# A graph network kernel: node blocks in two halves with two sets of buffers, and the sort's transfers issued elsewhere

## The edit

Three things are changed. The 16 attribute transfers are issued by ScalarE in the first stage (countwin) rather than in the sort. In the sort, SyncE loads the weights of a whole group at once (104 loads, two buffers, rather than 416 in four), and issues five `copy_tiles` of four copies in every group, 2,080 copies in all; none follow the last group, and the rows past the last tile copy row 0 to spare space. In the node stages, each block is cut into a half of 4 tiles and one of 3; the halves' operations are given to VectorE in turn, one of each, and each engine serves one half after the other. The inputs, results and transposed tiles have two sets of buffers, so that a block's load waits for the block two before it, and so do its results for the stores. All functions that node stages call become generators in the same manner; two of them are shown.

```diff
...
     def __init__(self, eng, sem):
         self.eng, self.sem, self.start, self.n = eng, sem, 0, 0
-    def link(self, ins):
+    def mark(self, ins):
         ins.then_inc(self.sem, 1)
         self.n += 1
+    def settle(self):
         self.eng.wait_ge(self.sem, self.start + self.n)
+    def link(self, ins):
+        self.mark(ins)
+        self.settle()
...
+def by_pairs(eng, count, body):
+    pairs = count // 2
+    body(0, 0)
+    body(1, 1)
+    if pairs > 1:
+        with eng.Fori(1, pairs) as h:
+            body(h * 2, 0)
+            body(h * 2 + 1, 1)
+    if count % 2:
+        body(count - 1, 0)
...
-        self.tile_rec = dram("tile_rec", (TPC, RUN * 4), I32)
+        self.copies = -(-TPC // (STEP * G))
+        self.tile_rec = dram("tile_rec", (self.copies * G * STEP, RUN * 4), I32)
         self.place_rows = [dram(f"place_rows{w}", (TPC, P), BF16) for w in range(2)]
...
             @block.sync
             def _(sp):
                 sp.dma_start(rec[:].rearrange("p t c -> p (t c)"), m.args["rec_by_dst"]).then_inc(rec_in, 16)
+            @block.scalar
+            def _(act):
+                for j in range(CHUNKS):
+                    act.dma_start(m.attr_rows[:, j * m.F:(j + 1) * m.F].rearrange("f (g p) -> f g p", p=P),
+                                  m.args["edge_attr_50"].rearrange("f (g j p) -> f j g p", j=CHUNKS, p=P)[:, j]
+                                  ).then_inc(m.attr_moved, 16)
             @block.vector
             def _(dve):
...
-        weight = s.sb("weight", [P, SLOTS, STEP * H])
+        weight = s.sb("weight", [P, 2, CHUNKS * H])
...
-        row = s.sb("row", [1, m.TPC], I32)
-        row_in, copied = s.sem("row_in"), s.sem("copied")
+        row = s.sb("row", [1, m.copies * G * STEP], I32)
+        row_clear, row_in, copied = s.sem("row_clear"), s.sem("row_in"), s.sem("copied")
         rec_in, chain, spare, sent = s.sem("rec_in"), s.sem("chain"), s.sem("spare"), s.sems("sent", 2)
-        weight_in = s.sems("weight_in")
+        weight_in = s.sems("weight_in", 2)
         (hots_ready, rows_ready, hiT_ready, hiT_kept, looked_up, counted, next_ready, picked, places_ready,
...
-                def turn(g, first):
-                    for b in range(SLOTS):
-                        if not first:
-                            sp.wait_ge(weights_ready, (g - 1) * SLOTS + b + 1)
-                        sp.dma_start(weight[:, b],
-                                     m.args["edge_attr_8"][:, bass.ds((g * SLOTS + b) * (STEP * H), STEP * H)]
-                                     ).then_inc(weight_in[b], 16)
-                        copy_tiles(m, sp, row, g * SLOTS + b, copied)
-                sp.dma_start(row[:], m.tile_row.rearrange("t c -> c t")).then_inc(row_in, 16)
+                def turn(g, par, first, last):
+                    until(sp, weights_ready, g - 1)
+                    sp.dma_start(weight[:, par], m.args["edge_attr_8"][:, bass.ds(g * (CHUNKS * H), CHUNKS * H)]
+                                 ).then_inc(weight_in[par], 16)
+                    for n in range(m.copies):
+                        copy_tiles(m, sp, row, g * m.copies + n, copied)
+                sp.wait_ge(row_clear, 1)
+                sp.dma_start(row[:, 0:m.TPC], m.tile_row.rearrange("t c -> c t")).then_inc(row_in, 16)
                 sp.wait_ge(row_in, 16)
-                turns(sp, G, turn)
-                if m.TPC > T:
-                    with sp.Fori(T // STEP, m.TPC // STEP) as k:
-                        copy_tiles(m, sp, row, k, copied)
-                sp.wait_ge(copied, 16 * m.TPC)
+                pairs_ahead(sp, G, turn)
+                sp.wait_ge(copied, 16 * STEP * G * m.copies)
             @block.gpsimd
             def _(pool):
                 def turn(g, par, first, last):
-                    hold(pool, weights_ready, (g + 1) * SLOTS, spare)
+                    hold(pool, weights_ready, g + 1, spare)
                     hold(pool, places_ready, g + 1, spare)
                     for t in range(CHUNKS):
                         pool.indirect_dma_start(
...
             @block.scalar
             def _(act):
-                act.wait_ge(rec_in, 16)
-                for j in range(CHUNKS):
-                    act.dma_start(m.attr_rows[:, j * G * P:(j + 1) * G * P].rearrange("f (g p) -> f g p", p=P),
-                                  m.args["edge_attr_50"].rearrange("f (g j p) -> f j g p", j=CHUNKS, p=P)[:, j]
-                                  ).then_inc(m.attr_moved, 16)
                 def keep_hiT(b, k):
                     act.wait_ge(hiT_ready, k + 1)
...
                             keep_hiT(b + 1, k + 1)
                     until(act, sent[par], (g - par) * (8 * CHUNKS))
-                    for b in range(SLOTS):
-                        act.wait_ge(weight_in[b], (g + 1) * 16)
-                        act.activation(rec_out[:, par, b * STEP:(b + 1) * STEP, 2:SREC].bitcast(F32),
-                                       weight[:, b].rearrange("p (t c) -> p t c", c=H), ACT.Copy
-                                       ).then_inc(weights_ready, 1)
+                    act.wait_ge(weight_in[par], (g - par) * 8 + 16)
+                    act.activation(rec_out[:, par, :, 2:SREC].bitcast(F32),
+                                   weight[:, par].rearrange("p (t c) -> p t c", c=H), ACT.Copy).then_inc(weights_ready, 1)
                 pairs_ahead(act, G, turn)
...
                 ch = Chain(dve, chain)
+                dve.memset(row[:], 0).then_inc(row_clear, 1)
                 dve.wait_ge(rec_in, 16)
...
+def in_turn(one, other):
+    for _ in itertools.zip_longest(one, other):
+        pass
 def node_stage(m, name, steps, products, asks=(), weights=(), rows=(), features=None,
                turned_in=None, buffers=(), stores=(), also=(), acc=None):
-    nc, NB, NI, F, ps = m.nc, m.NB, m.NI, m.F, m.ps
+    nc, NB, NI, ps = m.nc, m.NB, m.NI, m.ps
+    HALF = (slice(0, min(4, NB)), slice(min(4, NB), NB))
     with stage(m, name) as s:
-        v = BlockView()
-        v.m, v.s, v.ps, v.NB = m, s, ps, NB
-        v.x = s.sb("x", [P, NB, D])
-        v.y = s.sb("y", [P, NB, D])
-        v.tmp = s.sb("tmp", [P, NB, D])
-        v.yT = s.sb("yT", [P, NB * P])
-        v.small = s.sb("small", [P, 2, NB])
-        v.row = [s.sb(f"row{n}", [P, r.shape[0]]) for n, r in enumerate(rows)]
-        v.w = [s.sb(f"w{n}", [P, w.shape[1]]) for n, w in enumerate(weights)]
-        v.buf = {n: s.sb(n, [P, NB, width]) for n, width in buffers}
-        v.buf["y"] = v.y
-        const_in, chain, spare, x_in, stored, block_done = (s.sem(n) for n in (
-            "const_in", "chain", "spare", "x_in", "stored", "block_done"))
-        given, made, asked, answered = (s.sem(n) for n in ("given", "made", "asked", "answered"))
-        pe_steps = list(products)
-        if acc is not None:
-            v.sums = s.sb("sums", [P, NB, acc.shape[2]])
+        x = [s.sb(f"x{b}", [P, NB, D]) for b in range(2)]
+        yT = [s.sb(f"yT{b}", [P, NB * P]) for b in range(2)]
+        bufs = [{n: s.sb(f"{n}{b}", [P, NB, width]) for n, width in (("y", D), *buffers)} for b in range(2)]
+        tmp, small = s.sb("tmp", [P, NB, D]), s.sb("small", [P, 2, NB])
+        row = [s.sb(f"row{n}", [P, r.shape[0]]) for n, r in enumerate(rows)]
+        w = [s.sb(f"w{n}", [P, w.shape[1]]) for n, w in enumerate(weights)]
+        sums = s.sb("sums", [P, NB, acc.shape[2]]) if acc is not None else None
+        const_in, x_in, stored = s.sem("const_in"), s.sems("x_in", 2), s.sems("stored", 2)
+        chain, given, made, asked, answered, done = (s.sems(n, 2) for n in (
+            "chain", "given", "made", "asked", "answered", "done"))
         n_const = 16 * (len(weights) + len(rows))
-        NPROD, NASK = len(pe_steps), len(asks)
+        n_in, n_out = 16 * (1 + len(also)), 16 * len(stores)
+        NPROD, NASK = len(products), len(asks)
+        def view(b, h):
+            v, tiles = BlockView(), HALF[h]
+            v.m, v.ps, v.NB, v.half, v.row, v.w = m, ps, tiles.stop - tiles.start, h, row, w
+            v.x, v.tmp, v.small = x[b][:, tiles, :], tmp[:, tiles, :], small[:, :, tiles]
+            v.yT = yT[b][:, tiles.start * P:tiles.stop * P]
+            v.buf = {n: t[:, tiles, :] for n, t in bufs[b].items()}
+            v.y = v.buf["y"]
+            v.sums = sums[:, tiles, :] if sums is not None else None
+            return v
+        views = [[view(b, h) for h in range(2)] for b in range(2)]
         def block_rows(table, g, a, z):
             return table[bass.ds(g * (NB * P), NB * P), a:z].rearrange("(t p) c -> p t c", p=P)
...
         with nc.Block() as block:
             @block.sync
             def _(sp):
-                for w, d in zip(v.w, weights):
-                    sp.dma_start(w[:], d).then_inc(const_in, 16)
-                for r, d in zip(v.row, rows):
-                    sp.dma_start(r[:], d.unsqueeze(0).to_broadcast([P, d.shape[0]])).then_inc(const_in, 16)
```

(290 more changed lines are left out.)

12 lines of the change are left out of this document (3 added, 9 removed).

## The program it belongs to

```python
def segment_sum(v, seg): return jax.ops.segment_sum(v, seg, n)
# layer 0, GAT: softmax over incoming edges, summed back at the source
h = (x @ W).reshape(n, 8, 16)
coef = leaky((h * src_attn).sum(-1)[src] + (h * dst_attn).sum(-1)[dst])
v = exp(coef - segment_max(coef, dst)[dst]);  v = v / segment_sum(v, dst)[dst]
x = layernorm(x + segment_sum(h[dst] * v, src))
# layer 1, attention with edge weights edge_attr_8
q, k, v = x @ Wq + bq, x @ Wk + bk, x @ Wv + bv
s = einsum(q[src], k[dst]) * 16 ** -0.5 * edge_attr_8
vals = segment_sum(softmax_over_src(s) * v[dst], src)
x = layernorm(x + x + layernorm(vals @ Wo + bo) * gamma + beta)
# layer 2, GATv2 with self loops
xl, xr = x @ Wl, x @ Wr
a = softmax_over_dst(einsum(leaky(xl[src] + xr[dst]), att))
x = layernorm(x + elu(segment_sum(a * xl[src], dst) + bias))
# layer 3, filters made from edge_attr_50
Wf = (tanh(edge_attr_50 @ W_f1 + b_f1) @ W_f2 + b_f2) * cutoff(edge_weight)
agg = segment_sum((x @ W_in)[src] * Wf, dst)
x = layernorm(x + tanh(agg @ W_out + b_out) @ W_lin + b_lin)
```

## The kernel as it stood

| | us |
|---|---|
| busy: TensorE / VectorE / GpSimd / ScalarE | 11153.0 / 10428.1 / 10301.0 / 3468.1 |
| sort stage, from its first load to the first load of the stage behind it | 1026.52 to 3876.21 |
| node stages, from their first load to the first load behind them: n0 | 661.53 to 891.12 |
| n2 | 8622.56 to 9071.41 |
| n3 | 11634.01 to 12406.15 |
| n4 | 14918.08 to 15426.18 |
| n5, to the end | 17744.72 to 18172.0 |
| VectorE busy in the windows 650-900, 8600-9100, 11600-12400, 14850-15450, 17740-18172 | 89.30, 278.25, 490.30, 328.86, 183.47 |

### Profiler output for the unedited kernel

How to read it: one execution, slowest core, us unless ns; L and a number is a source line. 1 busy time by engine, 2 the same in 40 slices (tenths; PEclk the granted TensorE clock), 3 DMA queues, 4 the chain that set the end, 5 groups by cost and what they waited for, 6 DMA issues and landing times. The chain is left out here.

```text
span 18172.0 us, 349531 instructions
## 1 busy us (share of the span) xinstructions
PE 11153.0 (61%) x80807; PEld 9488.9 (52%) x80808; DVE 10428.1 (57%) x33932; ACT 3468.1 (19%) x9673; POOL 10301.0 (57%) x10474
## 2 busy tenths in 40 slices
PE   6315555517777666666277777525888861777773
PEld 5214444416666566665266666425666651555553
DVE  9627777724444455555566666566666655555544
ACT  0001111101111111111022222101222221333331
POOL 0017677627777677776066666304777740777770
PEclk9757777655555555555699999758999985888875
DMA  0140000022221233334144444302333332444451
GB/s 8 44 119 8 8 8 8 8 49 37 36 37 36 40 90 90 90 90 83 60 126 125 124 125 125 69 25 63 77 77 77 77 60 57 97 97 97 97 91 30
DMA packets 1430920, 1209.04 MB, mean 67 GB/s; under 512 B 561244, under 2 KB 1282432, under 8 KB 1428998
## 3 DMA queue, kind: packets, MB, share of 16 engines
q0 software_dynamic: 391168, 614.74, 15.6%
q1 hardware_dynamic: 815814, 491.15, 10.8%
q10 hardware_dynamic: 223808, 101.62, 2.0%
HBM read 1119.17 MB, written 133.57 MB: 69 GB/s over the span
## 5 line engine op out<-in xcount | busy, mean ns | idle before, releaser
L1107 POOL DMA_INDIRECT s_rows<-t_xl,s_rec x1760 | 1734.8, 986 | 1549.2 <-DMA s_rec<-src_slots 812.5
L1107 POOL DMA_INDIRECT s_rows<-t_kv,s_rec x1760 | 1717.3, 976 | 1280.8 <-issue 513.3
L2033 POOL DMA_INDIRECT s_rows<-t_h,s_idx x1760 | 1718.6, 976 | 1099.7 <-DMA s_idx<-src_slots 563.8
L793 POOL DMA_INDIRECT rec_by_src<-sort_rec_out,sort_pos_i x1664 | 1713.6, 1030 | 1004.6 <-issue 511.4
L1700 POOL DMA_INDIRECT s_rows<-t_ssrc,s_idx x1760 | 1683.0, 956 | 861.7 <-issue 534.9
L1483 POOL DMA_INDIRECT s_rows<-t_gat,s_rec x1760 | 1729.7, 983 | 601.7 <-issue 535.5
L1385 DVE TENSOR_TENSOR acc<-acc,ps 128x136 f32 (+1 forms) x3520 | 1050.2, 298 | 678.4 <-PE ps L1270 208.7
L1270 PE MATMUL ps<-s_msg,s_sel 128*128 128x136 f32 (+1 forms) x7040 | 1090.8, 299 | 375.7 <-DVE acc L1385 116.8
L1207 PE MATMUL ps<-s_hot,own 128*128 128x128 bf16 x10560 | 1243.5, 231 | 0.0
L861 PE MATMUL ps<-next_rank,sort_hiT 98*128 98x128 f32 x3328 | 623.7, 345 | 946.9 <-ACT sort_hiT L813 945.5
L1270 PEld LDWEIGHTS ps<-s_msg,s_sel 128*128 128x128 f32 x7040 | 919.9, 195 | 487.1 <-issue 297.4
(11 more groups left out here) (402 smaller groups left out, 26324.2 us busy)
## 6 DMA issues: line engine op xcount, KB each, us to landing
s_place<-place_rows SPq DMA_DIRECT2D x2200, 128.0 KB
s_attr<-attr_rows SPq DMA_DIRECT2D x1760, 25.0 KB
s_flags<-flag_rows SPq DMA_DIRECT2D x330, 128.0 KB
attr_rows<-in_edge_attr ACTq DMA_DIRECT2D x16, 2600.0 KB
tile_rec<-rec_rows SPq DMA_DIRECT2D x1792, 2.0 KB
s_rows<-t_ssrc,s_idx POOLq DMA_INDIRECT x1760
s_rows<-t_gat,s_rec POOLq DMA_INDIRECT x1760
s_rows<-t_kv,s_rec POOLq DMA_INDIRECT x1760
```

Of the source, the lines that this page charges most:

```text
L793: pool.indirect_dma_start(out=m.rec_by_src, out_offset=bass.IndirectOffsetOnAxis(ap=pos_i[:, par, t:t + 1], axis=0), in_=rec_out[:, par, t ...
L1107: pool.indirect_dma_start(out=rows[:, i, t, :], out_offset=None, in_=table, in_offset=bass.IndirectOffsetOnAxis(ap=other, axis=0)).then_in ...
L2033: pool.indirect_dma_start(out=rows[:, i, t, :], out_offset=None, in_=m.t_h3, in_offset=bass.IndirectOffsetOnAxis(ap=idx[:, i // SLOTS, (i ...
```

## On the chip

Change in run time: -4.2%.

The launch takes 17382.47 us (17371.68 to 17388.74, 4 runs) against 18138.26 us before: ratio 0.9582, 95% interval 0.9569 to 0.9594, 756 us less. The forecast was 17490 us with a range of 17320 to 17690 us. The span of the profiled execution is 17369.5 us (18172.0 before).

| stage | before, us | after, us | difference |
|---|---|---|---|
| start to n0 | 661.5 | 698.8 | +37 |
| n0 | 229.6 | 132.8 | -97 |
| sort | 2849.7 | 2790.4 | -59 |
| n2 | 448.9 | 303.9 | -145 |
| n3 | 772.1 | 577.6 | -195 |

A forecast was written before the change was run, and what follows sets the result against it. Stages were priced singly: node blocks bound by one serial chain, the changed sort by SyncE's issuing. 18136 - 615 (nodes) - 50 (sort) + 25 (first stage and next load) = 17496 us; predicted 17490 us, range 17320 to 17690 us.

The forecast's parts named there:

- Two sets of buffers: Node stages: two buffers take load and store off each block's serial chain, about 5.5 us a block, some 380 us over 70 blocks.
- Two halves: Node stages: VectorE works on one half while TensorE makes the other's product, giving only about 3.5 us a block, 245 us.
- Twice as many small instructions: Node stages: twice as many small VectorE instructions were said to cost a little; no separate size was given.
- The sort: Sort: ScalarE's issuing and the tail go, but SyncE becomes the limit at about 26.9 us a group; gain about 50 us.
- The first stage: First stage, ending at about 222 us: ScalarE's 234 us of issuing now runs there; some 25 us lost, next load included.
- The slower side: Sort and nodes: 32 us of SyncE a group and strict turns eating half the nodes' gain give about 18350 us; slower 0.02.

## Looking back

### Why the prediction held, and which term of it was too small

The main cause of the gain is the node stages (n0, n2, n3, n4, n5): 2386 us before, 1654 us after, 732 us of the 756 us that the launch became shorter. VectorE does the same work there (1262 and 1251 us busy) and waits less (1124 and 404 us idle). The rest of the change nearly cancels out.

- **Two sets of buffers.** Said: load and store are a serial part of each block, and taking them off gives about 5.5 us a block, 380 us over 70 blocks. With one set put back and the halves kept, the node stages took 2063 us, 409 us or 5.8 us a block more, and VectorE waited again for the stores of the block before, 81.9 us in n3 alone. The mechanism is shown, and the size was near.
- **Two halves.** Said: a product is still partly waited for, so that only about 3.5 us a block, 245 us, come back, less a little for the added instructions. With whole blocks put back and the two sets kept, the node stages took 1981 us, 328 us more, or 4.7 us a block. This is the term that was mis-sized. VectorE's listed waits for TensorE in n2 to n5 were 472 us with whole blocks and 228 us with halves, 244 us less, about as much as was said for all five stages. The forecast had nothing for what came on top. One part is the gaps between dependent operations: a whole operation of 1.09 us started every 1.12 us, and a pair of halves every 1.07 us, as the operation of one half starts while the other's is still ending. How the rest divides was not measured. TensorE's products also became shorter, as the granted clock rose in n5 from 0.56 with whole blocks to 0.72; this is a part of the shorter waits, and no run separates it.
- **Twice as many small instructions.** Said: a little loss. None is seen: VectorE's busy time in n5 is 181 us for 266 instructions and 185 us for 420, and over the five stages it fell from 1262 to 1251 us. The Trainium skill, in "VectorE: DVE Perf Modes", section "The TRN2 errata — SBUF-src ops pay a fixed extra latency per instruction", says that small tiles pay that latency once each and advises tiles of at least 512 elements. The trace agrees that each instruction has a fixed part: an operation took 0.69 us on 512 elements and 0.55 us on 384, 1.24 us together, where one on 896 took 1.09 us. But here the operations of the two halves did not wait for each other and overlapped at their ends, so that a pair started every 1.07 us and the fixed part cost no time.
- **The sort.** Said: the 234 us of ScalarE's issuing and the 173 us tail go, but SyncE becomes the limit with 26.9 us a group, so that only 50 us are gained. A group took 26.7 us on the mean, and 59 us were gained. (For the kernel before, 23.4 us a group was given from steps of 5.73 us; four of those make 22.9 us, and in mid-sort a group took 23.5 us, as one of its four steps took 6.3 us. Nothing else hangs on it.) Both parts that went were real waits: SyncE had waited 225.8 us for ScalarE behind the 16 transfers, and the tail had taken 172.65 us. That SyncE set the new pace is shown: no wait of it is listed in mid-sort, and with four steps of copies in a group and the tail put back, a group fell to about 21.7 us, the sort from 2790 to 2441 us and the launch to 17057.69 us. So this part of the change did harm: 2,080 copies replaced 1,792, and spreading the last 128 over the groups cost 349 us more than leaving them at the end. The Trainium skill, in "DMA: Bandwidth & Descriptors", section "Issuing engines are not separate DMA queues", says that the time to initiate a transfer is usually small relative to the transfer. No trace here gives the time of one such copy's data, so this is not compared; but for these copies of 2 KB the issuing is not to be left out: twenty of them took 25.05 us of SyncE, and this was the pace of the stage.
- **The first stage.** Said: about 25 us lost there and in the next load. It was 27 us there, since the stage ended when ScalarE had issued its 16 transfers, and 37 us by the start of n0. The 10 us more stand in the next load: VectorE waited for it for 16.3 us instead of 6.3 us, while the attributes were still being moved. That the one made the other slower is read from the trace; no run put these transfers back alone.
- **The slower side.** Said: about 18350 us if a group took 32 us of SyncE and the turns of the halves ate half of the node stages' gain. Neither came: a group took 26.7 us, and the halves added 328 us of gain.

Sum: -732 - 59 + 37 = -754 us, where -615 - 50 + 25 = -640 us was forecast. The difference is mostly the halves' term, 328 us where 245 us less a little was said; the buffers' term was 29 us too small.

### What to carry to other kernels

A serial chain on one engine is worth cutting where the trace shows that engine idle at each step: list what ends its waits, give the transfers a second set of buffers and the products a second independent half, and price each by its own waits, since the two gains added up here (409 and 328 us alone, 732 us together). Before work is spread over the turns of a loop to remove a tail, add up what the issuing engine already does in a turn: an engine that only issues transfers can be the slowest one, and here a tail of 173 us was cheaper than four more copies in each of 104 turns.

### What was not expected of the hardware

TensorE's granted clock rose in four of the five node stages as its work came more closely together, most of all in n5. There it was 0.54 before, 0.56 with whole blocks and two sets, 0.62 with halves and one set, and 0.72 with both, with the same 588 matmuls taking 140.5, 137.4, 118.5 and 105.5 us. The levels are 1.2 and 2.4 GHz, so the mean says how much of the stretch ran at the upper one. In n5 a gain on the chain thus came back a second time on the engine that the chain waits for. It is not so in every stage: n0, the fifth, went from 229.6 to 132.8 us with the same 196 matmuls, and there the clock stayed at 0.59 and 0.60 and TensorE's busy time at 46.8 and 46.5 us.

VectorE's operations of two independent halves overlap at their ends: in the changed kernel's n5 a half operation starts before the one ahead of it has ended (columns: start, length, engine, line, operation).

```profile
17227.20 0.55 DVE L2556 TENSOR_TENSOR n_x<-n_x,n_y 128x384 f32<-128x384 f32 x1
17227.67 1.14 DVE L2357 TENSOR_REDUCE n_small<-n_x 128x4 f32<-128x512 f32 x2
```

The first ends at 17227.75 us and the second starts at 17227.67 us. In n5 of the kernel before, dependent whole operations were 0.03 to 0.04 us apart:

```profile
17890.82 1.09 DVE L2332 TENSOR_TENSOR n_y<-n_x,n_small 128x896 f32<-128x896 f32 x1
17891.95 1.09 DVE L2333 TENSOR_TENSOR n_tmp<-n_y 128x896 f32<-128x896 f32 x1
```
